# The order of the products in a split-float32 down projection: halves by turns, or one half after the other

## The edit

For each chunk of the down product, the loop over the halves is moved outside of the loop over the three products. The six matmuls are the same ones with the same operands. The order was hi·hi into half 0, hi·hi into half 1, hi·lo into 0, hi·lo into 1, lo·hi into 0, lo·hi into 1; it becomes the three products of half 0, then the three of half 1. The stationary factor in order was at_hi four times, then at_lo twice; it becomes at_hi, at_hi, at_lo, at_hi, at_hi, at_lo. For the last batch of the last tile, which is called with one half at a time, nothing changes.

```diff
@@ -809,9 +809,9 @@
                         if head:
                             pe.wait_ge(w_done, GU_PIECES + k + 1)
                         r = chunk_rows[k]
-                        for t, (a, w) in enumerate(((at_hi, wd_hi), (at_hi, wd_lo), (at_lo, wd_hi))):
-                            for half in some:
-                                cols = halves[half]
+                        for half in some:
+                            cols = halves[half]
+                            for t, (a, w) in enumerate(((at_hi, wd_hi), (at_hi, wd_lo), (at_lo, wd_hi))):
                                 last = nc.tensor.matmul(d_banks[:, half, 0:cols.stop - cols.start],
                                                         a[0:r, s, n, :], w[0:r, k, cols],
                                                         start=(k == 0 and t == 0),
```

## The program it belongs to

```python
# x: (128, 32, 512) f32; F = 1376, rank 16, 16 adapters, SCALE = 0.5
def lora_add(base, inp, A, B):
    Ab = A[layer_idx][lora_indices]
    Bb = B[layer_idx][lora_indices]
    t = jnp.einsum('bri,bni->bnr', Ab, inp)
    return base + jnp.einsum('bor,bnr->bno', Bb, t) * SCALE
gate = lora_add(jnp.einsum('bnh,fh->bnf', x, W_gate), x, A_gate, B_gate)
up = lora_add(jnp.einsum('bnh,fh->bnf', x, W_up), x, A_up, B_up)
act = jax.nn.silu(gate) * up
down = lora_add(jnp.einsum('bnf,hf->bnh', act, W_down), act, A_down, B_down)
...
x = x + down                                            # indices itok_B_2_6
x = x + jnp.einsum('bct,bcd->bdt', x, weights[itok_B_0_15])
```

## Where the time went without the edit

| | |
|---|---|
| time, median of 3 runs | 983.32 us (982.93 to 983.38) |
| span of the profiled execution | 980.3 us |
| TensorE busy (matmul) | 961.5 us, 98% |
| TensorE weight loads, beside the matmuls | 868.8 us, 89% |
| VectorE busy | 461.9 us, 47% |
| ScalarE busy | 340.0 us, 35% |
| granted TensorE clock, mean | 0.992 of full |
| matmuls of the down product | 3 x 704 |

### Its profile

The page is one execution under the profiler, slowest core; times in us unless marked ns, Lnnn a source line. Parts: engine busy times, 40 slices in busy tenths (PEclk is TensorE's granted clock), DMA queues, the critical chain, the costliest instruction groups (busy, mean ns, idle before and its releaser), DMA issues.

```text
span 980.3 us, 16647 instructions
## 1 busy us (share of the span) xinstructions
PE 961.5 (98%) x5527; PEld 868.8 (89%) x5527; DVE 461.9 (47%) x870; ACT 340.0 (35%) x611; POOL 0.9 (0%) x7
## 2 busy tenths in 40 slices
PE   6989999999999999999999999999999999999998
PEld 5779999899899899899899899899898999998897
DVE  4854445344445344455344454344454444454433
ACT  4643334333334232334232334233334233343221
POOL 0000000000000000000000000000000000000000
PEclk9899999999999999999999999999999999999999
DMA  8854432334432434432434422434422334423300
GB/s 234 242 113 86 93 74 69 79 56 92 92 70 66 85 56 92 92 69 59 91 57 92 92 62 67 81 67 92 91 62 68 74 74 92 85 61 75 58 23 21
DMA packets 47521, 81.03 MB, mean 83 GB/s; under 512 B 12337, under 2 KB 31794, under 8 KB 45458
## 3 DMA queue, kind: packets, MB, share of 16 engines
q1 hardware_dynamic: 47506, 80.84, 38.0%
HBM read 72.42 MB, written 8.39 MB: 82 GB/s over the span
## 4 chain that ended last, share of the span: by engine, by line
PE 94%; DMA 2%; DVE 2%; SPq 1%; issue 0%; ACT 0%; ACTq 0%
PE d_banks L815 28%; PE gu_ps L767 17%; PE gu_ps L765 16%; PE gu_ps L764 16%; PE gu_ps L779 4%; PE gu_ps L781 4%; PE tr_ps L790 4%; DMA stage<-in_w_down 1%; DMA b_raw<-in_b_all 1%; PE d_banks L834 1%; PE d_banks L836 1%; PE t_bank L744 1%; PE mix_ps L847 1%; PE mix_ps L846 1%; PE mix_ps L848 1%; DVE b_gu L554 1%
## 5 line engine op out<-in xcount | busy, mean ns | idle before, releaser
L764 PE MATMUL gu_ps<-wgu_hi,xt_hi 128*128 128x480 f32 x768 | 300.1, 391 | 2.2 <-issue 1.3
L767 PE MATMUL gu_ps<-wgu_hi,xt_lo 128*128 128x480 f32 x768 | 293.2, 382 | 0.0
L765 PE MATMUL gu_ps<-wgu_lo,xt_hi 128*128 128x480 f32 x768 | 292.2, 381 | 0.0
L386 ACT ACTIVATE at_hi<-tr_ps 128x384 fp32r<-128x384 f32 (+2 forms) x128 | 55.3, 459 | 323.1 <-PE tr_ps L790 323.1
L764 PEld LDWEIGHTS gu_ps<-wgu_hi,xt_hi 128*128 128x128 f32 x768 | 145.1, 189 | 24.9 <-DVE wgu_lo L554 2.0
L554 DVE TENSOR_TENSOR at_lo<-tr_ps,at_hi 128x384 fp32r<-128x384 f32 (+2 forms) x128 | 63.8, 519 | 216.0 <-ACT at_hi L386 212.1
L767 PEld LDWEIGHTS gu_ps<-wgu_hi,xt_lo 128*128 128x128 f32 x768 | 144.6, 188 | 22.5
L765 PEld LDWEIGHTS gu_ps<-wgu_lo,xt_hi 128*128 128x128 f32 x768 | 145.0, 189 | 20.2
L815 PE MATMUL d_banks<-wd_hi,at_hi 128*128 128x256 f32 (+2 forms) x704 | 156.8, 303 | 0.6 <-DVE wd_lo L554 0.6
L815 PE MATMUL d_banks<-wd_lo,at_hi 128*128 128x256 f32 (+2 forms) x704 | 150.9, 295 | 0.0
L815 PE MATMUL d_banks<-wd_hi,at_lo 128*128 128x256 f32 (+2 forms) x704 | 150.8, 295 | 0.0
(11 more groups left out here) (61 smaller groups left out, 660.6 us busy)
## 6 DMA issues: line engine op xcount, KB each, us to landing
b_raw<-in_b_all SPq DMA_DIRECT2D x128, 204.0 KB, 5.8
a_raw<-in_a_all SPq DMA_DIRECT2D x128, 152.0 KB, 2.3
xt_raw<-in_x_cols SPq DMA_DIRECT2D x32, 256.0 KB, 6.6
xr<-in_x_rows SPq DMA_DIRECT2D x32, 256.0 KB, 2.9
out<-xr SPq DMA_DIRECT2D x32, 256.0 KB, 6.8
stage<-in_w_down SPq DMA_DIRECT2D x8, 256.0 KB, 4.4
mix_raw<-in_w_mix SPq DMA_DIRECT2D x128, 4.0 KB, 2.4
stage<-in_w_gu SPq DMA_DIRECT2D x8, 240.0 KB, 6.6
```

The lines of the kernel that those rows point to most:

```text
L386: return nc.scalar.activation(dst, src, ACT.Copy)
L764: nc.tensor.matmul(ps, xt_hi[:, p, c, :], w_hi, start=(c == 0), stop=False)
L765: nc.tensor.matmul(ps, xt_hi[:, p, c, :], w_lo, start=False, stop=False)
L767: last = nc.tensor.matmul(ps, xt_lo[:, p, c, :], w_hi, start=False, stop=(j == 0 and c == HC - 1))
```

## Measured

Run time stayed within half a per cent, up by 0.24%.

| | before | after |
|---|---|---|
| time, median of 9 runs | 983.32 us | 986.06 us |
| ratio, with its 95% interval | | 1.0024 (1.0014 to 1.0034) |
| span of the profiled execution | 980.3 us | 984.5 us |
| TensorE busy | 961.5 us | 964.9 us |
| granted TensorE clock, mean | 0.992 | 0.992 |

A forecast was written before the change was run, and what follows sets the result against it. The prediction took TensorE to bound the kernel where the change acts, the down product being 28% of the chain of waits. It summed 983.3 + 0.4 to about 983.6 us, range 982.0 to 986.4.

The forecast's parts named there:

- a case that was given 0.16: The whole kernel: the outcome "slower", against 0.76 for within 0.2% and 0.08 for faster.
- The premise: Around the down product TensorE never waits, so a pair's gain or loss is paid 1,056 times.
- a change of bank is worth nothing: Down product: pairs by turns at 0.4535 ns a column agree with the one-bank gate's 0.4542 within rounding.
- the gate product keeps its pace: Gate product, always in one bank: ten matmuls of 480 columns take 2.18 us, 0.4542 ns a column.
- The step that failed: Down product: a grouped pair priced at 576 x 0.4542 = 261.6 ns, 0.4 ns more, 0.4 us in all.
- A second step: Down product by turns: eight pairs of 256 and 320 columns take 2.09 us, 0.261 us a pair.
- The rival: Down product: three short products in one bank keep 0.120 us, not 0.116; 3.7 ns x 1,056, 987.2 us; slower had 0.16.

## Looking back

### Why the prediction was near in time and wrong in its reason

The prediction held that the order of the down product's matmuls changes next to nothing (983.6 us, within 0.2% at 0.76), and that it could only matter through the PSUM bank into which a matmul accumulates, the same as the one before it or another. The kernel took 986.06 us instead of 983.32 us, inside the range given (982.0 to 986.4), but slower by 0.24%, a case that was given 0.16.

**Main cause.** A chunk is 128 (the last one 96) of the 1,376 rows of the down weights: six matmuls, three products for each half. A tile's 11 chunks are worked in three batches, 0, 1 and 2, of 3, 4 and 4. The two halves have unequal column counts, 256 and 320, and by turns a matmul of 320 columns stands between two of 256. In batches 0 and 2, seven of the eleven chunks, these settled at a start-to-start distance of 120 ns for 256 columns and 140 ns for 320, 780 ns a chunk. Grouped by half, equal counts follow one another, and then 256 columns take 118 ns and 320 take 147.5 ns on average: 793 to 801 ns a chunk. A tile grew from 29.573 to 29.673 us, 3.1 us over 31 tiles, which is within the measured 1.4 to 3.3 us. TensorE waited for nothing in this time: it was busy for 888.00 of 888.00 us from 72 to 960 us in both kernels, so the loss is in the distance of the matmuls itself.

**It was shown to be the column counts.** With the banks by turns as before the change, but the counts grouped, the kernel took 985.42 us, 1.0036 of before (1.0021 to 1.0051), and 29.660 us a tile; every settled chunk took what it took after the change, to about 1 ns. With the banks grouped as after the change, but 256 and 320 columns by turns, it took 982.64 us, 0.9998 of before (0.9988 to 1.0008), and 29.567 us a tile, and eight of its eleven chunks belong to batches that settled at 780 ns. With both halves at 320 columns, by turns, a matmul took 147 ns. With the halves grouped and only the order of the stationary factor put back, the kernel took 987.05 us and a tile 29.673 us, as after the change. The bank and the stationary factor play no part that these runs could measure. No chunk with its counts grouped came to 780 ns in any run; those by turns could, but did not always.

**What was right.** The premise held that TensorE never waits there, so that ns of a pair come back a thousandfold. So did the view that a change of bank is worth nothing, and that the gate product keeps its pace (ten matmuls in 2.18 us before and after), but for the first few behind batch 1, which took 16 ns a tile more.

**The step that failed** is the price of a grouped pair (one matmul of 256 columns and one of 320) by the gate's pace: 576 columns at 0.4542 ns, 261.6 ns, 0.4 us in all. The gate's matmuls all have 480 columns; ns per column from one length doesn't carry to another. Grouped, a pair took a third of about 797 ns, 265.7 ns, 4 ns more than priced, and 4 ns x 1,056 pairs are over 4 us. What came back on batch 1 took a part of it off again: there the by-turns order had run at 267 ns a pair, so grouping it gained 16 ns a tile. That the time lay within the range was luck in part: without that gain, 16 ns in each of 31 tiles, it would by estimate have been 986.6 us.

**A second step** was to read the pace by turns from one stretch, that of batch 2 (0.261 us a pair), and to take it for all eleven chunks. The timeline before showed batch 1 at 3.20 us for 12 pairs, 0.267. Two stretches of the same instructions, with the same operand shapes, at different paces in one trace were the sign that the distance of matmuls is not a function of the columns alone; the prediction took no account of it.

**The rival was near in time for a wrong reason.** The prediction's way to slower had 256-column matmuls in one bank at 120 instead of 116 ns, 987.2 us. They were 117 to 120 ns apart before and 118 on average after; it was those of 320 columns that lost 7 ns in batches 0 and 2.

The Trainium skill, "TensorE: Matmul & The Clock Gate", section "Back-to-back issue gap", gives an isolated matmul of N columns N/2.4 + 2.5 ns at the full clock; by this page an estimate for a pair of 256 and 320 is 245 ns. No settled chunk here took under 777 ns, 259 a pair, so here the measurement decides. The section also says that in a stream where each matmul has a weight load both set the distance; no run here took the loads away, so their part isn't shown.

**What stays open.** Why a longer matmul between shorter ones can be cheaper was not found. Nor is it settled when alternation pays: by turns there are two settled patterns, 260 and 267 ns a pair. Before, batches 0 and 2 had the first and batch 1 the second; in the run with the banks grouped and the counts by turns, batches 1 and 2 had the first (780 ns a chunk) and batch 0 the second (800 to 803). So neither the place of the batch nor the bank picks the pattern. That it is how the stretch is entered is only a guess, though it fits: in that run the matmuls ahead of batch 2 and its first chunk start at the distances of before, and so does all of batch 2, while batch 0 begins with a chunk of another order of counts. The gate's matmuls, all of 480 columns, stand 210 to 222 ns apart too, in a series that every tile repeats, so equal neighbours alone don't fix a distance either.

### What to carry to other kernels

When TensorE is never idle, compare start-to-start distances in ns for each column count and each neighbour, in every stretch of a tile, instead of one ns-per-column figure. If a split is uneven, try long and short matmuls by turns, and time it: here chunks by turns took 780 ns in two batches of three and 797 to 803 in the third, and grouped by length 793 to 801 everywhere, while the bank and the stationary factor's order cost nothing measurable. To part causes that one loop exchange moves together, cross them: each one alone, with the same number of columns in all.

### What was not expected of the hardware

- The distance of two matmuls can depend on their neighbours' lengths: 320 columns took 140 ns between matmuls of 256 in seven of eleven chunks (147 to 153 in the other four), and 147 to 148 on average among equals, whatever the bank and the stationary factor did.
- The same order has two steady paces, 260 and 267 ns a pair, and every tile repeats them (29.573 us before the change, tile after tile, to 1 ns).
- Accumulating into the bank of the matmul just before costs nothing measurable: with the column counts grouped alike, the settled chunks took 793 to 801 ns with three in a row in one bank, and the same, chunk by chunk, with the banks by turns.
